# The cap of a 256-step scan, moved from a VectorE min to a Relu of ScalarE

## The chip, the cores and the metric

The kernel runs as one program on the eight cores of one Trainium2 chip, each core on its own batch element, with no traffic between cores. The time is the device time of the slowest core, in microseconds. Before the change it is 837.57 us (median of three runs, 836.94 to 838.21).

## What is computed

A macaron block on x of shape (8, 256, 128): half of a six-layer local-attention stack, then a memory block, then half of a second stack with the same weights. The change touches the memory block alone, whose core is a scan over 256 positions. With k, v and eta known beforehand, each step is

```
def step(M, kv):
    k_t, v_t = kv
    v_pred = jnp.einsum('bf,bfd->bd', k_t, M)
    surprise = jnp.linalg.norm(v_t - v_pred, axis=-1, keepdims=True)
    delta = k_t[:, :, None] * v_t[:, None, :]
    M = M + eta_c[None, :, None] * surprise[:, :, None] * delta
    return (_ln2(M), None)
```

where `_ln2` subtracts the mean of the whole matrix and divides by the root of its variance plus 1e-5. So a step needs two square roots: one for the surprise, one for the normalisation.

## The kernel before

The program is: first stack, middle part, second stack. The middle part prepares per-position factors (functions `mid_start_*`), runs the scan (`scan_dve`, `scan_act`, `scan_pool`, `scan_pe`) and writes the answers (`mid_end_*`). Each core holds every engine's instructions in an order written out by hand, with a semaphore for each dependency.

The scan never forms M in its steps. It carries ten scalars per step, the same in all 128 partitions, in a row `res` (buffer `g.res`, four rows in turn): among them tau (the variance with its epsilon, times a square), X (the squared norm of the value in unnormalised units plus the square of its prediction) and 2P (twice the inner product of value and prediction), and, at `ROOT_AT`, the root of tau. The squared surprise is X - 2P * root(tau), in the units of the carried row. It cannot be negative, but rounding could make it so, so 2P * root(tau) is first limited to X: that is the cap.

One step t of the loop, by engine:

- VectorE: `res` (L570, a multiply and add along ten results) needs the weight row `w_rows` of step t-1 and the polynomial `poly` of step t. Then `fac` (L542, the "bulk": it adds the step's change to the answers of up to 29 later positions). In three steps of sixteen one more piece of the chunk's fold follows (L550, L542 on `m`, L559), in one a reciprocal (L595). Then the cap (L597, `cap`), then the carry of step t+1 (L531, four products written into the PSUM row of coefficients, which needs PE's coefficients of step t+1), then `poly` of step t+1 (L538).
- ScalarE: the root of tau (L678), after `res`; the weight row of step t (L685), after the cap, as the root of X minus the cap, written to 20 places.
- POOL: the products for the coefficients of step t+2 (L773), after the bulk of step t.
- PE: the coefficients of step t+2 (L655, two passes of a float32 matmul with ones), after POOL. Sixteen steps are a chunk; in five steps of a chunk PE also makes a piece of the next change matrix (L621), in three a matmul of the fold.

The step's loop therefore closes in two ways: `res`, root, cap, weight row, `res`; and `res`, root, cap, carry, `poly`, `res`, the second because VectorE runs in order and the carry stands behind the cap. Both wait on ScalarE's root. The weight row that `poly` and the bulk read is that of the step before, so neither waits for the newest one.

Of the kernel before, what the change touches and what calls it, by code (L numbers as in the profile page):

```python
# [102 lines left out]
def build(nc, xT, w_qkv, w_o, w_1, w_2, smalls, scales, mem_w, consts, out, stacks=STACKS):  # L103
    ctx = ExitStack()
    with ctx:
# [6 lines left out]
        def sem(name):  # L112
            return ctx.enter_context(nc.semaphore(name))
# [76 lines left out]

        RESULTS, SLOTS = 10, 4
        ROW = RESULTS * SLOTS
        ONE_AT, ROOT_AT, RESULT_AT = 0, 1, 2
        U_AT, TAU_AT, X_AT, TWICE_P = RESULT_AT + 2, RESULT_AT + 3, RESULT_AT + 7, RESULT_AT + 9
        HUGE = 3e38

        T_S, T_R, T_XS, T_X1, T_X0, T_2VZ, T_P = 3, 5, 19, 21, 24, 35, 37
        BY_CARRY, BORDER, PRODUCTS = 11, 16, 6

        F_ZE, F_Z1, F_VV, F_Z2, ANSWERS, F_V, FACTORS = 1, 8, 9, 10, 12, 16, 20  # L200
# [1 line left out]
        def mid_buffers():  # L202
            alloc = ExitStack()

            def sb(name, shape):
                return alloc.enter_context(nc.sbuf_tensor(name, shape, F32))
            return dict(
                fac=sb("fac", [128, PAIRS_HELD, FACTORS]), w_rows=sb("w_rows", [128, 2 * STEPS + 1, ROW]), carry=sb("carry", [128, SEQ + 1, 2, 2]),
                terms=sb("terms", [128, SEQ + 2, ROW]),
                yn=sb("yn", [128, SEQ]), msq=sb("msq", [128, SEQ]), mlog=sb("mlog", [128, SEQ]), mrs=sb("mrs", [128, 2, SEQ]),  # L210
                neg=sb("neg", [64, 2, SEQ]), qT=sb("qT", [64, SEQ]), vT=sb("vT", [128, SEQ]), mem_T=sb("mem_T", [128, SEQ]),
                ke=sb("ke", [64, PAIRS_HELD, 2]), e32=sb("e32", [64, NCH, ROWS]), va=sb("va", [128, NCH, ROWS]),
                kk=sb("kk", [64, SEQ]), ee=sb("ee", [64, SEQ]), vsq=sb("vsq", [128, SEQ]), ones=sb("ones", [128, 128]),
                na=sb("na", [128, SEQ]), t1=sb("t1", [128, SEQ]), t2=sb("t2", [128, SEQ]), t3=sb("t3", [128, SEQ]), t4=sb("t4", [128, SEQ]),  z1=sb("z1", [128, SEQ]), z2=sb("z2", [128, SEQ]), ze2=sb("ze2", [128, SEQ]), kk2=sb("kk2", [64, SEQ]), ee2=sb("ee2", [64, SEQ]),
                e_rows=sb("e_rows", [128, NCH // TILE_CHUNKS, MEM]), va_rows=sb("va_rows", [128, NCH // TILE_CHUNKS, DIM]),
                gram=sb("gram", [128, NCH // TILE_CHUNKS, 2 * ROWS]), 
                e_scaled=sb("e_scaled", [128, MEM]),
                vv=sb("vv", [128, SEQ]), poly=sb("poly", [128, 2, ROW]), res=sb("res", [128, 4, RESULT_AT + RESULTS]),
                cap=sb("cap", [128, 2]), wc=sb("wc", [128, 2, STEPS]),
                f=sb("f", [128, 2]), f2=sb("f2", [128, 2]), m=sb("m", [64, DIM]),  # L220
            ), alloc

# [8 lines left out]

        root_done = sem("root_done")

        scanned, scan_ready, carry_done, capped, bulk_done = (
            sem("scanned"), sem("scan_ready"), sem("carry_done"), sem("capped"), sem("bulk_done"))
        f_done, wf_done, row_made, yscaled, er_done, m_done, yi_added = (
            sem("f_done"), sem("wf_done"), sem("row_made"), sem("yscaled"), sem("er_done"), sem("m_done"), sem("yi_added"))

# [43 lines left out]

            return 2 * (2 * HALF_WINDOWS * (s + 1) - (s + 1) // HALVES)

        CLEARS, HELD_ZEROS, ZEROS, STARTS_POOL = 11, 11, 16, 2

        def places(*names):

            return {name: n + 1 for n, name in enumerate(names)}

        MD_PE = places("centre", "variance", "k", "v", "q", "sums", "sv", "kk", "vv", "ee", "e_rows", "gram", "va_rows")
        MD_ACT = places("square", "log_both", "scale_both", "log", "scale", "exp_k", "v", "vsq", "e", "va", "e32", "esum", "ee", "exp_q", "ze", "v2",
                        "va_mean", "t9", "vv", "carry", "carry_eps", "gram", "e_rows", "z1_square", "z1_twice", "z2_square", "z2_twice", "va_rows")
        MD_DVE = places("skip", "eta_abs", "eta", "yn", "x", "min_k", "k", "kk", "kk2", "ee2", "min_q", "mean", "t2", "t6", "t8", "t1", "t5", "z1", "z2", "t7", "ze2",
                        "q", "vv_factor", "t4", "z12", "x1_part", "r", "x1", "s", "xs_part", "xs", "first")
# [79 lines left out]
        def mid_start_act(act):  # L375
# [31 lines left out]
            act.wait_ge(zeroed, HELD_ZEROS)  # L407
            act.wait_ge(md_act, MD_ACT["v"])
            act.activation(g.fac[:, 1:SEQ + 1, F_ZE], g.vT[:, :], ACT.Copy, scale=2.0 / MEM_SIZE).then_inc(md_act, 1)
            act.activation(g.fac[:, 1:SEQ, F_V], g.vT[:, 1:], ACT.Copy, scale=2.0).then_inc(md_act, 1)  # L410
            act.wait_ge(md_dve, MD_DVE["mean"])
            act.activation(g.va[:, :, STEPS:], by_chunk(g.na[:, :]), ACT.Copy).then_inc(md_act, 1)
            act.activation(g.t9[:, :], g.na[:, :], ACT.Square, scale=DIM ** -0.5).then_inc(md_act, 1)
# [112 lines left out]
        def carry(dve, t):  # L526

            dve.wait_ge(coef_full, t)
            if t > STEPS and t % STEPS < 2 and t < SEQ:
                dve.wait_ge(units_done, t // STEPS)  # L530
            dve.tensor_tensor(bank_o[t % 2][:, BY_CARRY:BY_CARRY + 32].rearrange("p (a b) -> p a b", b=16)[:, :, 0:8:4],  # L531
                              g.res[:, (t - 1) % 4, U_AT:TAU_AT + 1].unsqueeze(1).to_broadcast([128, 2, 2]), g.carry[:, t, :, :], ALU.mult)\
                .then_inc(carry_done, 1)
# [6 lines left out]
        def scan_dve(dve):  # L540
# [22 lines left out]
            for t in range(1, SEQ + 1):  # L563
                i, c, o = t - 1, t // STEPS, t % STEPS
                now, before = g.res[:, t % 4, :], i // STEPS
                rescale = o == 0 and t < SEQ
                w_row = g.w_rows[:, i % (2 * STEPS), :]

                dve.wait_ge(scan_ready, 2 * t)
                dve.tensor_tensor_scan(now[:, RESULT_AT:], w_row[:, 0:RESULTS], g.poly[:, t % 2, SLOTS - 1:ROW:SLOTS], 0.0, ALU.mult, ALU.add).then_inc(scanned, 1)  # L570
                if t == SEQ:
                    break
                if rescale:

                    w_row = g.w_rows[:, 2 * STEPS, :]
                    dve.wait_ge(wf_done, c)
                    dve.wait_ge(yscaled, c)

                if i % (STEPS // 2) == 0:
                    dve.wait_ge(z_full, 2 * i // STEPS + 1)  # L580
                wait(dve, bulk_done, min(t - 1, SEQ - 2))
                if c >= 1 and o == FOLD_AT[2] + 1:
                    dve.wait_ge(yi_added, c)
                at = t + 1 - STEPS * before
                end = min(STEPS * (before + 2), SEQ + 1)
                if t + 2 < end:
                    rest = g.fac[:, t + 2:end, ANSWERS:ANSWERS + 2]
                    stt(rest, changes(i)[:, at + 1:at + 1 + end - t - 2, :], w_row[:, 1:2], rest, ALU.mult, ALU.add).then_inc(bulk_done, 1)
                if c >= 1 and o in FOLD_AT:
                    if o == FOLD_AT[2]:  # L590
                        dve.wait_ge(bulk_done, t)
                    fold(c)[FOLD_AT.index(o)]()
                if o == FACTOR_AT and c + 1 < NCH:

                    dve.reciprocal(g.f[:, c % 2:c % 2 + 1], g.res[:, (t - 1) % 4, ROOT_AT:ROOT_AT + 1]).then_inc(f_done, 1)  # L595
                dve.wait_ge(root_done, t)
                dve.tensor_tensor_scan(g.cap[:, :], now[:, ONE_AT:TWICE_P + 1:TWICE_P - ONE_AT], now[:, ROOT_AT:X_AT + 1:X_AT - ROOT_AT], HUGE,  # L597
                                       ALU.mult, ALU.min).then_inc(capped, 1)
                carry(dve, t + 1)
                polynomials(dve, t + 1, w_row)  # L600
            dve.wait_ge(root_done, SEQ)
# [70 lines left out]
        def scan_act(act):  # L672
            act.wait_ge(md_dve, STARTS)
            for t in range(SEQ + 1):
# [3 lines left out]
                    act.activation(now[:, ROOT_AT:ROOT_AT + 1], now[:, TAU_AT:TAU_AT + 1], ACT.Sqrt).then_inc(root_done, 1)  # L678
                if t == SEQ:
                    break  # L680
                wait(act, capped, t)
                if t % STEPS == 0:

                    wait(act, wc_done, c - 1)
                act.activation(g.w_rows[:, t % (2 * STEPS), :].rearrange("p (a b) -> p a b", b=SLOTS)[:, :, 1:3],  # L685
                               g.cap[:, 1:2].unsqueeze(2).to_broadcast([128, RESULTS, 2]), ACT.Sqrt, bias=now[:, X_AT:X_AT + 1], scale=-1.0)\
                    .then_inc(scan_ready, 1)

        def zero_held(pool):
# [9 lines left out]
        def scan_pool(pool):  # L699
            pool.wait_ge(x_ready, 2 * STREAMS)  # L700
            for buffer, value in ((g.ones[:, :], 1.0), (g.ke[:, :, :], 0.0), (g.kk[:, 0:1], 0.0), (g.kk2[:, 0:2], 0.0), (g.ze2[:, 0:1], 0.0),
                                  (g.e32[:, :, STEPS:], 1.0), (g.res[:, :, :], 0.0), (g.m[:, :], 0.0), (g.cap[:, :], 0.0)):
                pool.memset(buffer, value).then_inc(cleared, 1)
            pool.wait_ge(cleared, CLEARS - 2)
            pool.memset(g.res[:, 0, TAU_AT:TAU_AT + 1], 1.0).then_inc(cleared, 1)
            pool.memset(g.res[:, :, ONE_AT], 1.0).then_inc(cleared, 1)
            for buffer in (g.terms[:, 0:4, :], g.terms[:, SEQ:, :], g.terms[:, 4:SEQ, 0:ROW:8], g.terms[:, 4:SEQ, 4:ROW:8],
                           g.terms[:, 4:SEQ, 11:30:2]):
                pool.memset(buffer, 0.0).then_inc(zeroed, 1)
# [11 lines left out]
            for part in range(4):  # L721
                mask_rows(0, part)
            pool.wait_ge(zeroed, ZEROS)
            pool.wait_ge(md_act, MD_ACT["v2"])
            pool.wait_ge(md_dve, MD_DVE["z2"])
            pool.tensor_tensor(g.terms[:, 1:SEQ, T_2VZ], g.fac[:, 1:SEQ, F_V], g.z1[:, 1:], ALU.mult).then_inc(start_pool, 1)
            pool.tensor_tensor(g.terms[:, 2:SEQ, T_P], g.fac[:, 2:SEQ, F_V], g.z2[:, 2:], ALU.mult).then_inc(start_pool, 1)
            for part in range(4, 8):
                mask_rows(0, part)
# [831 lines left out]
```

## Time and profile before

| | |
|---|---|
| median of three runs | 837.57 us |
| the profiled execution, its own time | 839.16 us |
| its span, slowest core (core 4) | 837.3 us |
| spans of the eight cores | 830.7 to 837.3 us |
| VectorE busy, share of the span | 598.0 us, 71% |
| ScalarE busy | 517.0 us, 62% |
| PE busy | 733.7 us, 88% |
| scan, from the first `res` to the last | 290.1 to 567.4 us |

Busy times are sums over the whole span, so they mix the two stacks with the scan. The scan is a serial loop: what matters in it is the length of one turn, and a turn is read from the starts of two successive `res` (L570).

### The profile page before, as it was taken

Reading aid. Unit: us, or ns where it says so; the run is one execution under the profiler, and the core shown is the slowest. Engines: PE = TensorE matmul, PEld = TensorE weight load, DVE = VectorE, ACT = ScalarE, POOL = GpSimd, SP = SyncE. Lnnn points to the kernel's source line nnn. Section 1 sums busy time; section 2 is a strip of 40 time slices with the busy share of each in tenths; the row PEclk is TensorE's granted clock in tenths of the full one; section 3 lists DMA queues with packets and bytes.
Section 4 is the critical chain, followed back from the end, with each engine's and each line's share of the span. In section 5 each row is a group of like instructions: output and inputs, shape, how many; then the busy total and the mean of one; then the engine's idle time right before and its main releaser. Section 6 shows DMA issues by size and latency. Waiting matters only on the chain.

```text
span 837.3 us, 24472 instructions; the slowest of 8 cores (830.7 to 837.3 us)
## 1 busy us (share of the span) xinstructions
PE 733.7 (88%) x9157; PEld 522.4 (62%) x9157; DVE 598.0 (71%) x2134; ACT 517.0 (62%) x1244; POOL 343.5 (41%) x615
## 2 busy tenths in 40 slices
PE   6899999899998788888888888889799999899997
PEld 3466666666666466666666666664466666666666
DVE  4576667777772688888888888883577767767773
ACT  3577777777773644444444444443477777777773
POOL 2454544445455732233233222221444545444440
PEclk9799999999999855555555555556899999999999
DMA  5735453535360000000000000000344453535220
GB/s 145 200 104 133 126 146 98 139 102 145 96 175 31 1 0 1 1 0 2 1 1 0 2 0 1 1 1 6 78 110 130 108 148 97 162 98 138 73 57 9
DMA packets 45599, 59.96 MB, mean 72 GB/s; under 512 B 9004, under 2 KB 27560, under 8 KB 45480
## 3 DMA queue, kind: packets, MB, share of 16 engines
q1 hardware_dynamic: 45480, 58.38, 26.0%
q8 instruction: 73, 1.20, 0.6%
q14 instruction: 46, 0.38, 0.2%
HBM read 34.26 MB, written 0.13 MB: 41 GB/s over the span
## 4 chain that ended last, share of the span: by engine, by line
PE 37%; DVE 22%; ACT 19%; issue 12%; SPq 5%; POOL 4%; DMA 2%; ACTq 0%; DVEq 0%; POOLq 0%
PE bank_p L951 6%; DVE poly L538 6%; PE bank_m L1042 5%; SPq L867 5%; PE bank_o L655 5%; PE bank_p L966 4%; DVE res L570 4%; DVE cap L597 3%; ACT L1273 3%; ACT res L678 3%; ACT v_rows L1154 3%; DVE bank_o L531 3%; PE bank_o L1021 2%; PE bank_m L1053 2%; PE bank_t L1004 2%
## 5 line engine op out<-in xcount | busy, mean ns | idle before, releaser
L655 PE MATMUL bank_o<-terms,ones 128*128 128x40 f32 x512 | 165.4, 424 | 35.2 <-POOL terms L773 25.4
L655 PEld LDWEIGHTS bank_o<-terms,ones 128*128 128x128 f32 x512 | 128.1, 311 | 86.7 <-POOL terms L773 61.6
L1488 POOL TENSOR_TENSOR turned<-prod 128x512 f32<-128x512 f32 x96 | 120.4, 1274 | 51.5 <-DVE prod L1324 51.5
L773 POOL TENSOR_TENSOR terms<-fac 128x20 f32<-128x20 f32 x254 | 56.9, 224 | 178.3 <-DVE fac L542 177.1
L951 PE MATMUL bank_p<-wqkv,xs 128*128 128x512 f32 x240 | 123.6, 629 | 5.4 <-DVE prod L1324 3.5
L685 ACT ACTIVATE w_rows<-cap,res 128x20 f32<-128x20 f32 x256 | 80.0, 312 | 71.4 <-DVE cap L597 70.1
L1482 POOL TENSOR_TENSOR diff<-diff,rnorm 128x512 f32<-128x512 f32 x48 | 50.1, 1044 | 135.5 <-DVE diff L1352 135.5
L678 ACT ACTIVATE res<-res 128x1 f32<-128x1 f32 x256 | 51.9, 203 | 78.4 <-DVE res L570 78.4
L1320 DVE TENSOR_TENSOR prod<-bank_p,rots 128x512 f32<-128x512 f32 x96 | 65.6, 683 | 33.0 <-ACT sq L1162 32.7
L1494 POOL TENSOR_TENSOR turned<-turned,rnorm 128x512 f32<-128x512 f32 x48 | 50.1, 1044 | 71.4 <-ACT rnorm L1170 67.7
L951 PEld LDWEIGHTS bank_p<-wqkv,xs 128*128 128x128 f32 x240 | 42.8, 195 | 51.0 <-issue 28.9
L1162 ACT ACTIVATE sq<-bank_p 128x512 f32<-128x512 f32 x96 | 56.8, 592 | 26.4 <-PE bank_p L951 23.8
L538 DVE TENSOR_TENSOR_SCAN poly<-w_rows,bank_o 128x40 f32<-128x40 f32 x256 | 60.4, 236 | 8.8
L966 PE MATMUL bank_p<-const,turned 128*128 128x128 f32 x384 | 56.5, 282 | 10.4 <-ACT v_rows L1154 7.1
L1324 DVE TENSOR_TENSOR prod<-bank_p,rots 128x512 f32<-128x512 f32 x96 | 65.2, 679 | 0.0
L597 DVE TENSOR_TENSOR_SCAN cap<-res 128x2 f32<-128x2 f32 x255 | 50.7, 199 | 19.0 <-ACT res L678 0.3
L1332 DVE TENSOR_REDUCE ssq<-sq 128x8 f32<-128x512 f32 x96 | 61.7, 665 | 0.0
L1021 PEld LDWEIGHTS bank_o<-v,probT 64*32 64x32 f32 x3072 | 33.8, 106 | 37.5 <-issue 35.7
L966 PEld LDWEIGHTS bank_p<-const,turned 128*128 128x128 f32 x384 | 43.9, 144 | 18.3 <-ACT v_rows L1154 13.9
L570 DVE TENSOR_TENSOR_SCAN res<-w_rows,poly 128x10 f32<-128x10 f32 x256 | 45.6, 178 | 8.9
L1042 PE MATMUL bank_m<-oT,wo 128*128 128x128 f32 x384 | 48.8, 280 | 0.0
L531 DVE TENSOR_TENSOR bank_o<-res,carry 128x4 f32<-128x4 f32 x256 | 41.9, 164 | 9.0 <-PE bank_o L655 8.3
(230 smaller groups left out, 1385.5 us busy)
## 6 DMA issues: line engine op xcount, KB each, us to landing
v<-v_rows SPq DMA_DIRECT2D x360, 65.0 KB
wqkv<-in_w_qkv SPq DMA_DIRECT2D x36, 512.0 KB, 4.7
wo<-in_w_o SPq DMA_DIRECT2D x12, 512.0 KB, 5.9
w<-in_w SPq DMA_DIRECT2D x12, 341.0 KB
scale_in<-in_scales SPq DMA_DIRECT2D x12, 128.0 KB, 3.5
w<-in_w SPq DMA_DIRECT2D x12, 128.0 KB
const<-in_consts SPq DMA_DIRECT2D x2, 256.0 KB, 8.2
w<-in_w SPq DMA_DIRECT2D x12, 42.5 KB
```

The lines of the kernel that those rows point to most:

```text
L531: dve.tensor_tensor(bank_o[t % 2][:, BY_CARRY:BY_CARRY + 32].rearrange("p (a b) -> p a b", b=16)[:, :, 0:8:4], g.res[:, (t - 1) % 4, U_AT: ...
L538: dve.tensor_tensor_scan(g.poly[:, t % 2, :], w_row, bank_o[t % 2][:, 0:ROW], 0.0, ALU.mult, ALU.add).then_inc(scan_ready, 1)
L570: dve.tensor_tensor_scan(now[:, RESULT_AT:], w_row[:, 0:RESULTS], g.poly[:, t % 2, SLOTS - 1:ROW:SLOTS], 0.0, ALU.mult, ALU.add).then_inc( ...
L597: dve.tensor_tensor_scan(g.cap[:, :], now[:, ONE_AT:TWICE_P + 1:TWICE_P - ONE_AT], now[:, ROOT_AT:X_AT + 1:X_AT - ROOT_AT], HUGE, ALU.mult ...
L655: pe.matmul(bank_o[t % 2][:, 0:ROW], g.ones[:, :], g.terms[:, t, :], start=True, stop=True).then_inc(coef_full, 1)
L678: act.activation(now[:, ROOT_AT:ROOT_AT + 1], now[:, TAU_AT:TAU_AT + 1], ACT.Sqrt).then_inc(root_done, 1)
L685: act.activation(g.w_rows[:, t % (2 * STEPS), :].rearrange("p (a b) -> p a b", b=SLOTS)[:, :, 1:3], g.cap[:, 1:2].unsqueeze(2).to_broadcas ...
L951: pe.matmul(fill_bank[i][:, :], xs[:, HALF * j:HALF * j + HALF], wqkv[:, p, at:at + GROUP], start=True, stop=True).then_inc(proj_full, 1)
L966: last = pe.transpose(bank_p[n % 2][:, 128 * c:128 * c + 128], turned[:, n, 128 * c:128 * c + 128], ident)
L1042: last = pe.matmul(bank_m[:, 0:HALF], wo[:, p, c, :], oT[:, s % 2, c, :], start=(c == 0), stop=(c == PAIRS - 1))
L1320: dve.tensor_tensor(prod[:, n % 2, 0, :].rearrange("p (h d) -> p h d", d=HEAD_DIM), bank, c_table, ALU.mult).then_inc(prod_done, 1)
L1488: pool.tensor_tensor(turned[:, n, :], prod[:, n % 2, 0, :], prod[:, n % 2, 1, :], ALU.add).then_inc(turned_done, 1)
```

## The change

The cap leaves VectorE. ScalarE makes a Relu between its two roots: it computes max(0, X + root(tau) * (-2P)), with the scale read from `res` at `ROOT_AT` and the bias from `res` at `X_AT`, both one value per partition, into a new one-column buffer `square`. The weight row is then a plain root of `square`, with no bias from `res`. For this the factor behind 2P is made with the other sign (`scale=-2.0` in `mid_start_act`), so the row holds -2P. The constant 1 that the old cap multiplied with leaves the row, and with it one memset. VectorE's carry gets a wait on `scanned`, the semaphore of its own `res`. At t = 0 ScalarE makes one Relu more, ahead of the first weight row.

```
-                dve.wait_ge(root_done, t)
-                dve.tensor_tensor_scan(g.cap[:, :], now[:, ONE_AT:TWICE_P + 1:TWICE_P - ONE_AT], now[:, ROOT_AT:X_AT + 1:X_AT - ROOT_AT], HUGE,
-                                       ALU.mult, ALU.min).then_inc(capped, 1)
                 carry(dve, t + 1)
```
```
             dve.wait_ge(coef_full, t)
+            wait(dve, scanned, t - 1)
```
```
-                wait(act, capped, t)
+                wait(act, root_done, t)
+                act.activation(g.square[:, :], now[:, MINUS_2P:MINUS_2P + 1], ACT.Relu, bias=now[:, X_AT:X_AT + 1], scale=now[:, ROOT_AT:ROOT_AT + 1])\
+                    .then_inc(floored, 1)
+                act.wait_ge(floored, t + 1)
                 if t % STEPS == 0:
 
                     wait(act, wc_done, c - 1)
                 act.activation(g.w_rows[:, t % (2 * STEPS), :].rearrange("p (a b) -> p a b", b=SLOTS)[:, :, 1:3],
-                               g.cap[:, 1:2].unsqueeze(2).to_broadcast([128, RESULTS, 2]), ACT.Sqrt, bias=now[:, X_AT:X_AT + 1], scale=-1.0)\
+                               g.square[:, :].unsqueeze(2).to_broadcast([128, RESULTS, 2]), ACT.Sqrt)\
                     .then_inc(scan_ready, 1)
```
```
-            act.activation(g.fac[:, 1:SEQ, F_V], g.vT[:, 1:], ACT.Copy, scale=2.0).then_inc(md_act, 1)
+            act.activation(g.fac[:, 1:SEQ, F_V], g.vT[:, 1:], ACT.Copy, scale=-2.0).then_inc(md_act, 1)
```

ScalarE's order where the scan begins, before (`fac` and `va_rows` are the last of the preparation, `w_rows` the weight row, `res` the root):

```order
L427 ACTIVATE fac<-z 128x254
L429 ACTIVATE va_rows<-bank_m 128x512 [waits md_pe]
L685 ACTIVATE w_rows<-cap,res 128x10x2 [waits md_dve]
L678 ACTIVATE res<-res 128x1 [waits scanned]
L685 ACTIVATE w_rows<-cap,res 128x10x2 [waits capped]
```

In a step ScalarE waits twice for VectorE: for `res`, then for the cap.

The same place in the changed kernel, whose lines stand a few numbers off:

```order
L428 ACTIVATE va_rows<-bank_m 128x512 [waits md_pe]
L679 ACTIVATE square<-res 128x1 [waits md_dve]
L685 ACTIVATE w_rows<-square 128x10x2 [waits floored]
L675 ACTIVATE res<-res 128x1 [waits scanned]
L679 ACTIVATE square<-res 128x1 [waits root_done]
```

The Relu (L679) stands between the root and the weight row, each of the three waiting for the one before it on the same engine; no table load stands among them.

VectorE's order in a step with a piece of the fold, as the difference of the two (`m` is the held memory, `bank_o` the coefficients that the carry writes into):

```order
 L570 SCALAR_TENSOR_TENSOR res<-w_rows,poly 128x10 [waits scan_ready]
 L542 SCALAR_TENSOR_TENSOR fac<-bank_p,w_rows,fac 128x26x2 [waits bulk_done]
 L542 SCALAR_TENSOR_TENSOR m<-m,f,bank_m 64x128 [waits mp_full]
-L597 SCALAR_TENSOR_TENSOR cap<-res 128x2 [waits root_done]
-L531 TENSOR_TENSOR bank_o<-res,carry 128x2x2 [waits coef_full]
+L531 TENSOR_TENSOR bank_o<-res,carry 128x2x2 [waits scanned,coef_full]
 L538 SCALAR_TENSOR_TENSOR poly<-w_rows,bank_o 128x40 [waits carry_done]
```

The cap and its wait for ScalarE are gone; the carry and `poly` now follow the bulk or the fold at once, and `res` alone still waits for ScalarE.

## Rows read from the trace of the kernel before

**Rows 1.** Busy times by stretch, the scan: engines in order, granted clock, DMA.
```profile
290.00:567.60 277.60, 242.28 (x760) 181.20 (x761) 231.78 (x1336) 131.39 (x510) 84.45 (x369) 0.50 0.00 1
```
**Rows 2.** The chain that ended last, in the scan, its shares by line.
```profile
by line: DVE poly L538 17.2%; PE bank_o L655 13.6%; DVE res L570 12.1%; DVE cap L597 10.5%; ACT res L678 9.0%; issue 8.3%; DVE bank_o L531 7.7%; DVE fac L542 5.3%; PE bank_s L621 5.0%; PE bank_p L621 4.7%; POOL terms L773 2.5%; DVE m L542 1
```
**Rows 3.** Timeline of one free step: start us, us, engine, line, operation.
```profile
443.03 0.18 DVE L570 TENSOR_TENSOR_SCAN res<-w_rows,poly 128x10 f32<-128x10 f32 x1
...
443.12 0.24 DVE L542 SCALAR_TENSOR_TENSOR fac<-bank_p,w_rows,fac 128x34 f32<-128x34 f32 x1
443.24 0.20 ACT L678 ACTIVATE res<-res 128x1 f32<-128x1 f32 x1 [0.25 <-DVE res L570]
...
443.48 0.21 DVE L597 TENSOR_TENSOR_SCAN cap<-res 128x2 f32<-128x2 f32 x1
443.61 0.15 DVE L531 TENSOR_TENSOR bank_o<-res,carry 128x4 f32<-128x4 f32 x1
443.72 0.31 ACT L685 ACTIVATE w_rows<-cap,res 128x20 f32<-128x20 f32 x1 [0.27 <-DVE cap L597]
443.80 0.24 DVE L538 TENSOR_TENSOR_SCAN poly<-w_rows,bank_o 128x40 f32<-128x40 f32 x1
...
444.07 0.18 DVE L570 TENSOR_TENSOR_SCAN res<-w_rows,poly 128x10 f32<-128x10 f32 x1
```
**Rows 4.** The chain by time, three steps around a chunk's border.
```profile
444.07 0.18 DVE res L570
...
445.71 0.85 PE bank_s L621 x2
...
447.66 0.19 DVE res L570
```
**Rows 5.** The chain by time, three steps around a chunk's first piece.
```profile
437.62 0.18 DVE res L570
...
438.98 0.88 PE bank_s L621 x2
...
440.95 0.19 DVE res L570
```
**Rows 6.** All of one line: count, least, median and most ns, first and last start.
```profile
L570 DVE TENSOR_TENSOR_SCAN res<-w_rows,poly x256: 177/178/179, 290.1 to 567.4; 128x10 f32<-128x10 f32 x128
```
**Rows 7.** Timeline of the scan's second `res`.
```profile
292.22 0.18 DVE L570 TENSOR_TENSOR_SCAN res<-w_rows,poly 128x10 f32<-128x10 f32 x1
```
**Rows 8.** Groups of ScalarE by shape: busy us, mean ns, idle before.
```profile
L685 ACT ACTIVATE w_rows<-cap,res 128x20 f32<-128x20 f32 x256 | 80.0, 312 | 71.4 <-DVE cap L597 70.1 <-DVE res L521 1.3
...
L678 ACT ACTIVATE res<-res 128x1 f32<-128x1 f32 x256 | 51.9, 203 | 78.4 <-DVE res L570 78.4
...
L1170 ACT ACTIVATE rnorm<-nlog,const 128x16 f32<-128x16 f32 x48 | 14.8, 307 | 1.7
...
L1167 ACT ACTIVATE nlog<-ssq 128x16 f32<-128x16 f32 x48 | 10.2, 212 | 9.7 <-DVE ssq L1337 9.7
...
L403 ACT ACTIVATE ee<-ke,eta 64x256 f32<-64x256 f32 x1 | 0.5, 507 | 0.0
...
L405 ACT ACTIVATE neg<-neg 64x256 f32<-64x256 f32 x1 | 0.4, 402 | 0.0
```
**Rows 9.** Timeline of ScalarE, from the preparation to the first weight row.
```profile
272.33 0.47 ACT L385 ACTIVATE mlog<-bank_m,const 128x256 f32<-128x256 f32 x1 [0.79 <-PE bank_m L333]
272.83 0.42 ACT L387 ACTIVATE mrs<-mlog 128x256 f32<-128x256 f32 x1
...
275.86 0.36 ACT L395 ACTIVATE vT<-bank_s 128x256 f32<-128x256 f32 x1
276.13 0.36 ACT L396 ACTIVATE vsq<-bank_s 128x256 f32<-128x256 f32 x1
...
287.42 0.31 ACT L685 ACTIVATE w_rows<-cap,res 128x20 f32<-128x20 f32 x1 [1.33 <-DVE res L521]
```
**Rows 10.** Groups of VectorE in the scan, the longest piece of the fold.
```profile
L542 DVE SCALAR_TENSOR_TENSOR m<-m,f,bank_m 64x128 f32<-64x128 f32 x15 | 4.9, 328 | 0.0
```

More of the change, by code:

```diff
@@ L192, in build @@
         ROW = RESULTS * SLOTS
[L193 to L197, printed above, removed]
+        ROOT_AT, RESULT_AT = 0, 1
+        U_AT, TAU_AT, X_AT, MINUS_2P = RESULT_AT + 2, RESULT_AT + 3, RESULT_AT + 7, RESULT_AT + 9
+        T_S, T_R, T_XS, T_X1, T_X0, T_VZ, T_P = 3, 5, 19, 21, 24, 35, 37
         BY_CARRY, BORDER, PRODUCTS = 11, 16, 6
@@ L218, in mid_buffers @@
                 vv=sb("vv", [128, SEQ]), poly=sb("poly", [128, 2, ROW]), res=sb("res", [128, 4, RESULT_AT + RESULTS]),
-                cap=sb("cap", [128, 2]), wc=sb("wc", [128, 2, STEPS]),
+                square=sb("square", [128, 1]), wc=sb("wc", [128, 2, STEPS]),
                 f=sb("f", [128, 2]), f2=sb("f2", [128, 2]), m=sb("m", [64, DIM]),
@@ L232, in build @@
         root_done = sem("root_done")
-        scanned, scan_ready, carry_done, capped, bulk_done = (
-            sem("scanned"), sem("scan_ready"), sem("carry_done"), sem("capped"), sem("bulk_done"))
+        scanned, scan_ready, carry_done, floored, bulk_done = (
+            sem("scanned"), sem("scan_ready"), sem("carry_done"), sem("floored"), sem("bulk_done"))
         f_done, wf_done, row_made, yscaled, er_done, m_done, yi_added = (
@@ L283, in v_copies @@
             return 2 * (2 * HALF_WINDOWS * (s + 1) - (s + 1) // HALVES)
-        CLEARS, HELD_ZEROS, ZEROS, STARTS_POOL = 11, 11, 16, 2
+        CLEARS, HELD_ZEROS, ZEROS, STARTS_POOL = 10, 11, 16, 2
         def places(*names):
@@ L291, in build @@
         MD_PE = places("centre", "variance", "k", "v", "q", "sums", "sv", "kk", "vv", "ee", "e_rows", "gram", "va_rows")
-        MD_ACT = places("square", "log_both", "scale_both", "log", "scale", "exp_k", "v", "vsq", "e", "va", "e32", "esum", "ee", "exp_q", "ze", "v2",
+        MD_ACT = places("square", "log_both", "scale_both", "log", "scale", "exp_k", "v", "vsq", "e", "va", "e32", "esum", "ee", "exp_q", "ze", "v_minus2",
                         "va_mean", "t9", "vv", "carry", "carry_eps", "gram", "e_rows", "z1_square", "z1_twice", "z2_square", "z2_twice", "va_rows")
@@ L701, in scan_pool @@
             for buffer, value in ((g.ones[:, :], 1.0), (g.ke[:, :, :], 0.0), (g.kk[:, 0:1], 0.0), (g.kk2[:, 0:2], 0.0), (g.ze2[:, 0:1], 0.0),
-                                  (g.e32[:, :, STEPS:], 1.0), (g.res[:, :, :], 0.0), (g.m[:, :], 0.0), (g.cap[:, :], 0.0)):
+                                  (g.e32[:, :, STEPS:], 1.0), (g.res[:, :, :], 0.0), (g.m[:, :], 0.0), (g.square[:, :], 0.0)):
                 pool.memset(buffer, value).then_inc(cleared, 1)
-            pool.wait_ge(cleared, CLEARS - 2)
+            pool.wait_ge(cleared, CLEARS - 1)
             pool.memset(g.res[:, 0, TAU_AT:TAU_AT + 1], 1.0).then_inc(cleared, 1)
-            pool.memset(g.res[:, :, ONE_AT], 1.0).then_inc(cleared, 1)
             for buffer in (g.terms[:, 0:4, :], g.terms[:, SEQ:, :], g.terms[:, 4:SEQ, 0:ROW:8], g.terms[:, 4:SEQ, 4:ROW:8],
@@ L723, in scan_pool @@
             pool.wait_ge(zeroed, ZEROS)
-            pool.wait_ge(md_act, MD_ACT["v2"])
+            pool.wait_ge(md_act, MD_ACT["v_minus2"])
             pool.wait_ge(md_dve, MD_DVE["z2"])
-            pool.tensor_tensor(g.terms[:, 1:SEQ, T_2VZ], g.fac[:, 1:SEQ, F_V], g.z1[:, 1:], ALU.mult).then_inc(start_pool, 1)
+            pool.tensor_tensor(g.terms[:, 1:SEQ, T_VZ], g.fac[:, 1:SEQ, F_V], g.z1[:, 1:], ALU.mult).then_inc(start_pool, 1)
             pool.tensor_tensor(g.terms[:, 2:SEQ, T_P], g.fac[:, 2:SEQ, F_V], g.z2[:, 2:], ALU.mult).then_inc(start_pool, 1)
```

## The prediction

> **What bounds the kernel now.** I read the busy times by stretch first: the scan is 277.6 us of the span, PE's granted clock is 0.50 in all of it (the 1.2 GHz level), and no engine is full, VectorE with 231.8 and PE with 242.3 us coming nearest [rows 1]. The reader is to see there that the scan is not short of an engine's time but waits, so next comes the chain. Its shares by line are those of one loop: `poly`, `res`, cap, root and carry, and PE with the coefficients (L655) and the pieces (L621) [rows 2]. The weight row (L685) is not on it at all, which misleads, as the third view shows.
>
> That view is the timeline of one free step [rows 3]. `res` starts at 443.03 and again at 444.07: one turn is 1.04 us. From `res` two branches run over the root (443.24) and the cap (443.48). One goes on to the weight row on ScalarE, 443.72 to 444.03; the other to carry and `poly` on VectorE, which ends at 444.04. They end 0.01 us apart, and the chain names only the later. So the step has two nearly equal limits, and an edit must shorten both to gain and lengthen only one to lose. The branch over ScalarE is 0.178 + 0.203 + 0.21 + 0.312 = 0.903 us of work ([rows 6, 8] for the means, [rows 3] for the cap), so the four joints between its members take 1.04 - 0.903 = 0.137, or 0.034 each.
>
> Two places of a chunk are bound by PE instead. Around the border, three steps take 447.66 - 444.07 = 3.59 us, and a piece of 0.85 us stands on the chain between the two ends [rows 4]. Around the first piece, three steps take 440.95 - 437.62 = 3.33 us [rows 5]. There are 15 of each. The whole scan is 567.4 - 290.1 = 277.3 us [rows 6] with 255 turns; the first is 2.1 us (290.1 to 292.22) and belongs to the preparation [rows 6, 7]. What is left, 277.3 - 2.1 - 15 x 3.59 - 15 x 3.33 = 171.4 us, is 164 free turns of 1.045 us.
>
> **The change part by part.** *VectorE loses the cap.* Its branch is then `res`, bulk, carry, `poly`. In the worst step, with the 0.328 us piece of the fold [rows 10]: the bulk starts 0.09 and ends 0.33 after `res` starts; VectorE's independent neighbours overlap by 0.08 (the carry starts at 443.61, the cap ends at 443.69) [rows 3]; so the piece ends at 0.58, the carry at 0.65, `poly` after a joint at 0.92, and `res` could start at 0.96. The new wait on `scanned` is met 0.21 after `res` starts, while the bulk still runs, so it delays nothing and nobody queues behind it. This branch no longer sets the turn if the other is longer than 0.96.
>
> *ScalarE gets the Relu between its roots.* The new branch is `res`, root, Relu, weight row, `res`: again four joints. Joints within ScalarE are no shorter than those between engines: L387, which needs L385's result, starts at 272.83, 0.03 after L385 ends at 272.80 [rows 9]. Without Relu and weight row the turn is 0.178 + 0.203 + 4 x 0.034 = 0.517 us.
>
> What the two cost hangs on the per-partition operands. L1170 (16 columns, bias from a buffer) takes 307 ns, L1167 (16 columns, none) 212: such an operand is 95 ns. As a scale it is no cheaper: L403 takes 507 and L405 402 at 256 columns, 105 more, though its strided input may have a part in that [rows 8]. The weight row loses one: 312 - 95 = 217 ns. The Relu has two, bias and scale. No row of this trace has an ACTIVATE with two, so its price is bounded: 203 ns of the one-column root, plus 95 if the two are fetched together, plus 190 if one after the other, plus 210 by the dearer row. I take 203 + 190 = 393, since both rows show an operand's price in full and nothing shows one hidden. In sum the roots, the Relu and the row cost what the two roots cost now, one more 203, and p = one operand more: the turn is 0.517 + 0.393 + 0.217 = 1.127 us, which is 1.032 + p with p = 0.095.
>
> The Trainium skill ("ScalarE: Activation LUTs", section "What ACT_TABLE_LOAD costs") puts an ACTIVATE without such operands at 186 ns + 0.833 ns a column, and each operand at about 93. By it the Relu is an estimated 373 and the row 203, the turn 1.093, and the sum +7.9 instead of +14.2 us. The row of the one-column root shows 203 where that gives 187, so the rows decide.
>
> *Sum.* Free turns: 164 x (1.127 - 1.045) = +13.4 us. First-piece places: three turns are now 3.38 against PE's 3.33, 15 x 0.05 = +0.8. Border places: 3.38 against 3.59, PE still ends last, 0; if that cover were gone, three turns would cost 3 x (1.127 - 1.045) = 0.25 more there, 15 x 0.25 = 3.7 us. The first turn: the Relu at t = 0 puts 0.43 us ahead of a weight row that ends at 287.73 [rows 9], while the first `res` starts at 290.1 [rows 6]: 2.4 us of cover, 0. The sign of -2.0 and the memset that falls away: 0 (at most the 0.21 of a cap, once). POOL and PE keep their instructions in number and place. Together **+14.2 us**. The profiled execution took 839.16 us, so it would take 853.4; the median of the runs is 1.6 lower, 837.57, and against it the forecast is **851.8 us**.
>
> **The rivals.** *(a) The two operands of the Relu are fetched together* (p near nothing). Place: L679 of the change; the mechanism is one fetch that serves scale and bias. Then the Relu takes 298 ns and the turn is 1.032: 164 x (1.032 - 1.045) = -2.1, **835.4 us, faster**. It decides from p = 0.013 down. For it: both lie in one row of `res`. Against: an operand costs its 95 ns also where there is only one to fetch and the data beside it is as small, so the fetches do not hide behind the fetch of the data [rows 8]. Chance 0.12.
>
> *(b) ScalarE's own joints vanish.* L396 starts at 276.13, 0.09 before L395 ends at 276.22 [rows 9]; if the two new joints overlapped like that, the turn would be 1.127 - 2 x 0.124 = 0.88, and 164 x (0.88 - 1.045) = -27 gives **about 811**, where PE's 242 of 277 us [rows 1] would be near. Against: L396 does not need L395's result, and where one does (L387) the joint is 0.03. The skill's same section says that back-to-back ACTIVATEs overlap by about 93 ns; this trace agrees for L395 and L396 and does not for the dependent pair, which the three here are. Chance 0.01.
>
> *(c) The weight row does not get shorter* (its 312 ns are the strided, repeated output and not the bias): turn 0.517 + 0.393 + 0.312 = 1.222, +29.0 on the free turns, +5.0 and +1.1 at the two places, **872.7 us**. Against: L1170 has 307 with 16 plain columns and one operand, so the stride costs 5 ns at most [rows 8]. Chance 0.02.
>
> *(d) The second operand costs half* (p = 0.048): turn 1.080, 164 x 0.035 = +5.7, **843.3 us**. For it stands only that the two could overlap in part. Chance 0.05.
>
> *(e) The change does not do what it says*, a table load coming with each Relu: the order of ScalarE shows none between the roots, so I give it nothing. Nor does the cap's share of the chain [rows 2] come off the time: the Relu takes the cap's place in the same loop.
>
> **How the numbers follow.** The forecast has 0.80; the time is its own. Its bounds are the dearer operand (p = 0.105: turn 1.137, 15.1 + 1.2 = +16.3, 853.9). A measurement of this kernel tells about 0.2% (1.7 us) from no change. Faster beyond that is most of (a), whose -2.1 is just over the bound, and (b): 0.10. Within it: the rest of (a): 0.03. Slower: forecast, (c), (d): 0.87. The range that holds 8 in 10 takes in the forecast, its upper bound with 2 us for the joints, and (d): 842 to 856. It leaves out (a), (b) and (c).
>
> **What would show it.** In the changed profile the Relu's group should show a mean near 393 ns and the weight row's near 217; starts of `res` in free steps 1.127 apart, border places still 3.59, first-piece places 3.38. The chain should be `res`, root, Relu, weight row, with `poly` and carry gone from it in free steps, and VectorE idle before `res` for some 0.2 to 0.4 us a step, ended by ScalarE. A Relu of about 300 ns, or a turn under 1.045, proves the step on the operands wrong; a turn of 1.127 with a Relu of less would put the error into the joints. Border places over 3.6 would mean that PE's chain has grown, which nothing here foresees.

## The result, and the profile after

The changed kernel takes 850.90 us (median of four runs, 850.06 to 853.36) against 837.89 us for the kernel before (four runs): the ratio is 1.0161, with a 95% interval of 1.0138 to 1.0185. It is slower by 13.0 us; the forecast was 851.8 us, 14.2 us slower than the 837.57 us that were known then. The profiled execution took 850.62 us. Executions counted as slow, in which cores of one die ran at a lower granted clock, are left out of the medians and ratios given here and below.

The groups of ScalarE by shape, in the changed kernel (busy us, mean ns of one, idle before), answer to [rows 8]:

```profile
L679 ACT ACTIVATE square<-res 128x1 f32<-128x1 f32 x256 | 98.9, 386 | 9.8 <-DVE res L520 1.3
...
L685 ACT ACTIVATE w_rows<-square 128x20 f32<-128x20 f32 x256 | 56.5, 221 | 8.0
L675 ACT ACTIVATE res<-res 128x1 f32<-128x1 f32 x256 | 51.9, 203 | 70.2 <-DVE res L570 70.2
```

A one-column root takes 203 ns, and a one-column Relu with two operands (a bias and a scale read per partition from a buffer) 386. They differ by 183 ns, twice the 91 ns by which the weight row fell, from 312 to 221, when it lost its one operand.

The chain that ended last, in the changed kernel's scan, its shares by line; it answers to [rows 2]:

```profile
by line: ACT square L679 27.8%; ACT w_rows L685 16.1%; ACT res L675 14.9%; DVE res L570 14.4%; issue 13.9%; PE bank_o L652 6.4%; PE bank_s L618 2.3%; PE bank_p L618 2.0%; DVE poly L538 1.5%; DVE bank_o L531 1.3%; POOL terms L778 1.2%; POOL 
```

Before, `poly` and the cap led the list; now three ACTIVATEs and `res` hold 73% of it, and `poly` and the carry have sunk to 1.5 and 1.3%. One step of that chain by time (start us, us, what):

```profile
442.42 0.19 DVE res L570
442.61 0.02 issue
442.64 0.21 ACT res L675
442.85 0.03 issue
442.87 0.40 ACT square L679
...
443.29 0.23 ACT w_rows L685
443.52 0.02 issue
443.54 0.19 DVE res L570
```

`res` starts 1.12 us apart. Each of the three ACTIVATEs starts about 0.03 us after the instruction that it needs has ended, on the same engine as between engines. The same place on VectorE, in its timeline:

```profile
442.42 0.18 DVE L570 TENSOR_TENSOR_SCAN res<-w_rows,poly 128x10 f32<-128x10 f32 x1 [0.40 <-ACT w_rows L685]
442.52 0.26 DVE L542 SCALAR_TENSOR_TENSOR fac<-bank_p,w_rows,fac 128x44 f32<-128x44 f32 x1
442.90 0.20 DVE L531 TENSOR_TENSOR bank_o<-res,carry 128x4 f32<-128x4 f32 x1
443.13 0.24 DVE L538 TENSOR_TENSOR_SCAN poly<-w_rows,bank_o 128x40 f32<-128x40 f32 x1
443.54 0.18 DVE L570 TENSOR_TENSOR_SCAN res<-w_rows,poly 128x10 f32<-128x10 f32 x1 [0.17 <-ACT w_rows L685]
```

VectorE now ends its part early and waits for the weight row. Over all steps the trace shows, for `res` and those waits ahead of it that are longer than 0.15 us:

```profile
L570 DVE TENSOR_TENSOR_SCAN res<-w_rows,poly x256: 177/179/182, 288.0 to 578.9; 128x10 f32<-128x10 f32 x128
its engine sat idle before it (us, times) until:
  ACT w_rows L685: 61.9, 191
```

That is 0.32 us on average in 191 steps. In the kernel before VectorE was idle ahead of `res` for 8.9 us in all, 0.035 a step, which is the joint alone: both branches ended together [rows 3]. The scan is now 578.9 - 288.0 = 290.9 us, 13.6 longer than the 277.3 of [rows 6]. On all eight cores it takes 290.6 to 291.4 us, before 277.2 to 277.6. Outside it nothing moved beyond the spread of the cores in the two profiled executions: it begins at 283.7 to 290.1 us before and 284.8 to 289.0 after, and 267.0 to 270.4 and 266.5 to 272.1 us follow it. Through that spread the times differ by 13.0 us and the scans by 13.6.

The border of a chunk, in the chain by time, answers to [rows 4]:

```profile
449.14 0.18 DVE res L570
...
450.78 0.85 PE bank_s L618 x2
451.63 0.59 PE bank_o L652 x2
...
452.25 0.23 DVE bank_o L531
...
452.77 0.19 DVE res L570
```

Three steps take 3.63 us there, and PE's piece still stands on the way: PE, not ScalarE, ends last in this place, as before (3.59). The 0.04 do not come from PE. The carry (`bank_o`, L531) starts 3.11 us after the first `res` in both kernels; in the kernel before it stands in the chain as

```profile
447.18 0.18 DVE bank_o L531
```

with the next `res` at 447.66 [rows 4]. So the carry is what got longer, 0.23 us of the chain against 0.18.

### The profile page after: what moved, and what is told of

It reads as the page before. It is cut to its first block, busy times and chain, and to the rows that moved or that the text cites. A ratio compares the mean times of both kernels' runs of the same rounds, so it can differ in the third digit from the quotient of the medians.

```text
span 848.8 us, 24697 instructions; the slowest of 8 cores (844.2 to 848.8 us)
## 1 busy us (share of the span) xinstructions
PE 733.9 (86%) x9157; PEld 521.9 (61%) x9157; DVE 559.0 (66%) x1879; ACT 592.4 (70%) x1500; POOL 342.4 (40%) x614
## 4 chain that ended last, share of the span: by engine, by line
ACT 36%; PE 31%; issue 12%; DVE 11%; SPq 4%; POOL 3%; DMA 1%; ACTq 0%; DVEq 0%; POOLq 0%
ACT square L679 10%; PE bank_p L950 6%; ACT w_rows L685 6%; PE bank_m L1041 5%; ACT res L675 5%; DVE res L570 5%; SPq L866 4%; PE bank_p L965 4%; ACT L1272 3%; ACT v_rows L1153 2%; PE bank_m L1052 2%; PE bank_o L652 2%; PE bank_t L1003 2%; PE bank_o L1020 2%; DVE prod L1323 2%
## 5 line engine op out<-in xcount | busy, mean ns | idle before, releaser
L679 ACT ACTIVATE square<-res 128x1 f32<-128x1 f32 x256 | 98.9, 386 | 9.8 <-DVE res L520 1.3
L685 ACT ACTIVATE w_rows<-square 128x20 f32<-128x20 f32 x256 | 56.5, 221 | 8.0
L531 DVE TENSOR_TENSOR bank_o<-res,carry 128x4 f32<-128x4 f32 x256 | 44.5, 174 | 22.0 <-PE bank_o L652 18.3
```

Source lines behind the costliest of these rows:

```text
L679: act.activation(g.square[:, :], now[:, MINUS_2P:MINUS_2P + 1], ACT.Relu, bias=now[:, X_AT:X_AT + 1], scale=now[:, ROOT_AT:ROOT_AT + 1])\
```

## The experiments

Three theories were put against each other. **O**: every operand that an ACTIVATE reads per partition costs it 90 to 95 ns, and the turn follows. **H**: the price is the third ACTIVATE and its joint. **F**: the scale is dear because the same engine wrote it just before.

### The Relu without its scale

```
-  act.activation(g.square[:, :], now[:, MINUS_2P:MINUS_2P + 1], ACT.Relu, bias=now[:, X_AT:X_AT + 1], scale=now[:, ROOT_AT:ROOT_AT + 1])\
+  act.activation(g.square[:, :], now[:, MINUS_2P:MINUS_2P + 1], ACT.Relu, bias=now[:, X_AT:X_AT + 1])\
...
```

> Of the changed kernel the Relu's scale is taken away (it floors X - 2P without the root, so the weights are others). Theory O (every per-partition operand costs ScalarE 90 to 95 ns, and the turn follows one for one): Relu 293 ns, weight row 221, turn 0.517 + 0.293 + 0.221 = 1.03 us, places bound by PE again visible, time 832 to 837, below before by 0 to 5 us. Rival F (the scale is dear because the same engine wrote it just before): Relu nearer 203 to 230 than 293. Rival H (what costs is the third ACTIVATE and its joint, not the operands): Relu stays near 386, time near 851.

Measured: 838.74 us against 840.28 for the kernel before, ratio 0.9982 (0.9963 to 1.0002).

### The Relu without its bias

```
-  act.activation(g.square[:, :], now[:, MINUS_2P:MINUS_2P + 1], ACT.Relu, bias=now[:, X_AT:X_AT + 1], scale=now[:, ROOT_AT:ROOT_AT + 1])\
+  act.activation(g.square[:, :], now[:, ROOT_AT:ROOT_AT + 1], ACT.Relu, scale=now[:, ROOT_AT:ROOT_AT + 1])\
...
```

> Of the changed kernel the Relu's bias is taken away and its input is the root itself (it makes root times root, so the weights are others); the scale is still the root, written just before by the same engine. O: Relu 293 ns, turn 1.03, time 832 to 837, the same as with the bias alone. F: Relu 350 or more, since the fresh operand stays. H: Relu near 386, time near 851.

Measured: 840.40 us against 840.28, ratio 1.0006 (0.9976 to 1.0035).

### The Relu without operands

```
-  act.activation(g.square[:, :], now[:, MINUS_2P:MINUS_2P + 1], ACT.Relu, bias=now[:, X_AT:X_AT + 1], scale=now[:, ROOT_AT:ROOT_AT + 1])\
+  act.activation(g.square[:, :], now[:, X_AT:X_AT + 1], ACT.Relu)\
...
```

> Of the changed kernel the Relu has neither bias nor scale (it floors X alone, so the weights are others); instructions, order and waits stay. O: Relu 203 ns, ScalarE's turn 0.94 us where it binds; PE and the steps with a piece then end last in many steps, so the scan gains less than 255 x 0.18 = 46 us: 275 to 280 us before less 10 to 16, time 822 to 828, faster than both kernels. H: time near 851.

Measured: 830.19 us against 840.28, ratio 0.9886 (0.9830 to 0.9942).

The Relu's group in the three runs, ScalarE's groups from 292 to 560 us of each span; with the bias alone:

```profile
L679 ACT ACTIVATE square<-res 128x1 f32<-128x1 f32 x248 | 73.0, 295 | 8.0
```

with the scale alone:

```profile
L679 ACT ACTIVATE square<-res 128x1 f32<-128x1 f32 x248 | 73.1, 295 | 8.1
```

with neither:

```profile
L679 ACT ACTIVATE square<-res 128x1 f32<-128x1 f32 x253 | 51.3, 203 | 8.0
```

With both it was 386. So 203, 295, 295, 386: one operand costs 92 ns, the second 91, bias and scale alike. F falls, since the scale written one instruction earlier by the same engine costs what the bias does. H falls too: with every instruction, wait and joint still there, the Relu without operands takes no more than a root, and the kernel is faster than before. O's turns came out where ScalarE binds: 1.03 us with one operand, 0.93 to 0.94 with none.

The times of the one-operand kernels were put at 832 to 837 us, 0 to 5 below the kernel before. They came at 838.7 and 840.4, where the kernel before itself took 840.28, so one is 1.5 us below it and the other 0.1 above; neither ratio is clear of noise. Their traces are sharper: the scan takes 566.6 - 291.0 = 275.6 and 564.8 - 288.9 = 275.9 us, some 1.5 less than 277.3. Without operands 822 to 828 was expected, 9.6 to 15.6 us below the 837.57 known then, and 10.1 was measured. But the scan gave back only 8.5 us (277.3 to 268.8), less than the 10 to 16 expected: its turns are near ScalarE's 0.94 in about half of the steps alone.

### One operand more in the kernel before

```
-  act.activation(now[:, ROOT_AT:ROOT_AT + 1], now[:, TAU_AT:TAU_AT + 1], ACT.Sqrt).then_inc(root_done, 1)
+  act.activation(now[:, ROOT_AT:ROOT_AT + 1], now[:, TAU_AT:TAU_AT + 1], ACT.Sqrt, scale=now[:, ONE_AT:ONE_AT + 1]).then_inc(root_done, 1)
```

> The kernel before, with one operand more: the root's scale is the column of ones in res, so nothing computed changes, no ACTIVATE is added and the cap stays on VectorE. O: the root takes 298 ns, both branches of a turn get longer by 0.095, free turns 1.04 to 1.135, 164 x 0.093 = 15 and about 1 to 2 at the pieces: time 852 to 856. H: no change, 838.

Measured: 847.64 us against 840.28, ratio 1.0090 (1.0062 to 1.0118); slower, with no ACTIVATE added and the cap where it was, which H excludes. But the size missed O: about 7.5 us by the ratio (the scan, 576.9 - 291.1 = 285.8 us, is 8.5 longer), where 14 and more were expected. A turn is 1.09 us and not 1.135. The root in this run (groups of ScalarE, 292 to 560 us) and the cap (all of its line: least, median and most ns) tell where:

```profile
L678 ACT ACTIVATE res<-res 128x1 f32<-128x1 f32 x239 | 70.4, 294 | 68.1 <-DVE res L570 68.1
```
```profile
L597 DVE TENSOR_TENSOR_SCAN cap<-res x255: 161/163/164, 291.7 to 576.3; 128x2 f32<-128x2 f32 x128
its engine sat idle before it (us, times) until:
  ACT res L678: 34.9, 180
```

The root did take 91 ns more. The cap took 163 ns, where in a free step of the kernel before it took 210 [rows 3]: 47 ns given back by the next member of the loop. 1.045 + 0.091 - 0.047 = 1.089, which is the turn. What the shorter cap goes with is POOL's work beside it. The free step of the kernel before, whose cap starts at 443.48 and takes 0.21 [rows 3], has

```profile
443.45 0.22 POOL L773 TENSOR_TENSOR terms<-fac 128x20 f32<-128x20 f32 x1 [0.82 <-DVE fac L542]
```

and a step of this run

```profile
440.19 0.22 POOL L773 TENSOR_TENSOR terms<-fac 128x20 f32<-128x20 f32 x1 [0.87 <-DVE fac L542]
440.30 0.16 DVE L597 TENSOR_TENSOR_SCAN cap<-res 128x2 f32<-128x2 f32 x1 [0.18 <-ACT res L678]
```

There the cap follows POOL's start by 0.03 us, here by 0.11. In the kernel before 199 of the 255 caps start 6 to 64 ns after an instruction of POOL and take 173 to 231 ns; 183 of them end 235 to 238 ns after POOL's start, wherever they began. The other 56, which start within 6 ns of POOL's start or more than 90 ns after it, take 143 to 164. In this run the root's 91 ns have moved the cap out of that stretch: none starts in it, and all take 161 to 164, with an idle engine ahead of them or without. No run moved POOL's instruction alone, so that it is what delays VectorE's, and by what means, is not shown.

### One operand more in the changed kernel

```
-  g.square[:, :].unsqueeze(2).to_broadcast([128, RESULTS, 2]), ACT.Sqrt)\
+  g.square[:, :].unsqueeze(2).to_broadcast([128, RESULTS, 2]), ACT.Sqrt, scale=g.ones[:, 0:1])\
...
```

> Of the changed kernel the weight row gets an operand back: its scale is a column of ones, so nothing computed changes. O: weight row 221 + 92 = 313 ns, the turn 1.12 + 0.09 = 1.21 us in every step, border places 3 x 1.21 = 3.64 now bound by ScalarE as well: 254 x 1.212 + 2.1 = 310 us of scan against 291, 18 to 20 us over changed, 33 over before, ratio 1.037 to 1.042. H: no change against changed, 1.016.

Measured: 871.70 us against 838.37, ratio 1.0397 (1.0376 to 1.0419). ScalarE's groups from 292 to 600 us:

```profile
L679 ACT ACTIVATE square<-res 128x1 f32<-128x1 f32 x253 | 97.8, 387 | 8.4
L685 ACT ACTIVATE w_rows<-square,ones 128x20 f32<-128x20 f32 x253 | 79.2, 313 | 8.2
```

The weight row is back at 313, turns are 1.21 to 1.22 us, the border places too, and the scan is 602.2 - 291.7 = 310.5 us. Where one engine's chain sets every turn, a price on it counts one for one in each turn; the 33 us over the kernel before are also about what rival (c) of the prediction would have cost (35).

### One part of the change alone: the carry ahead of the cap

```
             dve.wait_ge(coef_full, t)
+            wait(dve, scanned, t - 1)
...
+                carry(dve, t + 1)
                 dve.wait_ge(root_done, t)
                 dve.tensor_tensor_scan(g.cap[:, :], ...
...
-                carry(dve, t + 1)
                 polynomials(dve, t + 1, w_row)
```

> The kernel before, with one part of the change alone: the carry moves ahead of the cap (with the wait on its own res that this needs), the cap stays on VectorE. If the freed VectorE branch were worth something by itself, free turns go from 1.045 to ScalarE's branch, 1.03, 2 us in all. Against it: the carry waits for PE's coefficients, and the cap, and with it the weight row, now stands behind that wait. In the steps where the coefficients come last (about five of sixteen) I expect 0.1 to 0.15 more: in sum 2 to 8 us slower than before, ratio 1.002 to 1.010.

Measured: 847.00 us against 838.37, ratio 1.0109 (1.0085 to 1.0133): slower, just past the upper end of what was expected. VectorE's timeline of one step, with ScalarE's weight row:

```profile
435.33 0.21 DVE L551 TENSOR_TENSOR e_scaled<-e_rows,bank_t 128x64 f32<-128x64 f32 x1
...
435.68 0.17 DVE L532 TENSOR_TENSOR bank_o<-res,carry 128x4 f32<-128x4 f32 x1
...
435.76 0.15 DVE L599 TENSOR_TENSOR_SCAN cap<-res 128x2 f32<-128x2 f32 x1
...
435.95 0.31 ACT L686 ACTIVATE w_rows<-cap,res 128x20 f32<-128x20 f32 x1 [0.49 <-DVE cap L599]
```

ScalarE's root has ended at 435.46 there; the cap starts at 435.76, behind a carry that began at 435.68, and ScalarE sits idle for 0.49 us. Over the scan ScalarE waits 92.6 us for the cap where it waited 70 before [rows 8]. The steps that got longer are not five of a chunk's sixteen but nine, by 0.06 to 0.10 us each (medians over the chunks). That PE's coefficients hold the carry in all of them is not shown: its waits for PE of more than 0.15 us grew from 6.1 us in all to 17.1. Freeing the carry from the cap is no gain while the cap stays on VectorE.

### One root in place of the Relu and the root

```
-            act.activation(g.fac[:, 1:SEQ, F_V], g.vT[:, 1:], ACT.Copy, scale=-2.0).then_inc(md_act, 1)
+            act.activation(g.fac[:, 1:SEQ, F_V], g.vT[:, 1:], ACT.Copy, scale=-2.0 * (1 - 2.0 ** -18)).then_inc(md_act, 1)
...
-                act.activation(g.square[:, :], now[:, MINUS_2P:MINUS_2P + 1], ACT.Relu, bias=now[:, X_AT:X_AT + 1], scale=now[:, ROOT_AT:ROOT_AT + 1])\
-                    .then_inc(floored, 1)
-                act.wait_ge(floored, t + 1)
...
-                               g.square[:, :].unsqueeze(2).to_broadcast([128, RESULTS, 2]), ACT.Sqrt)\
+                               now[:, MINUS_2P:MINUS_2P + 1].unsqueeze(2).to_broadcast([128, RESULTS, 2]), ACT.Sqrt, bias=now[:, X_AT:X_AT + 1],
+                               scale=now[:, ROOT_AT:ROOT_AT + 1])\
...
```

> Of the changed kernel the Relu goes away and the weight row is one root of root times -2P plus X, with both operands on it. It leaves out the floor at zero; in its place the inner product is taken 4 millionths smaller. O: weight row 203 + 2 x 92 + about 18 for its 20 columns = 405 ns, three joints in place of four, ScalarE's turn 0.178 + 0.203 + 0.405 + 3 x 0.034 = 0.89 us where it binds, 0.23 less than changed; but the kernel with a Relu without operands already had ScalarE's turn at 0.94 in half of its steps and gained 8.5 us on the scan only, since PE and the fold end last in the others, so 1 to 4 us more than that: ratio to before 0.982 to 0.990. H (the third ACTIVATE and its joint are the price, operands are not): turn 0.178 + 0.203 + 0.22 + 3 x 0.034 = 0.70, PE alone binds.

Measured: 828.55 us against 838.37, ratio 0.9880 (0.9854 to 0.9906), in the range expected; faster than both kernels. The weight row with two operands takes 407 ns, and turns bound by ScalarE are 0.89 us. Yet the scan is 555.6 - 289.7 = 265.9 us, only 2.9 less than with the operand-free Relu's 268.8 (288.8 to 557.6), within the 1 to 4 expected. Where the rest went, in its timeline at a step's end:

```profile
438.00 0.65 PE L652 MATMUL bank_o<-terms,ones 128*128 128x40 f32 x2 [0.52 <-POOL terms L776]
...
438.45 0.41 ACT L682 ACTIVATE w_rows<-res 128x20 f32<-128x20 f32 x1
...
438.69 0.17 DVE L531 TENSOR_TENSOR bank_o<-res,carry 128x4 f32<-128x4 f32 x1 [0.36 <-PE bank_o L652]
...
438.90 0.24 DVE L538 TENSOR_TENSOR_SCAN poly<-w_rows,bank_o 128x40 f32<-128x40 f32 x1
439.17 0.18 DVE L570 TENSOR_TENSOR_SCAN res<-w_rows,poly 128x10 f32<-128x10 f32 x1
```

The weight row ends at 438.86, and `res` could follow; it waits for `poly`, which waits for the carry, which waited 0.36 us for PE's coefficients. Over the scan's middle the carry waits for PE for 31.0 us, against 6.1 in the kernel before:

```profile
L531 DVE TENSOR_TENSOR bank_o<-res,carry 128x4 f32<-128x4 f32 x248 | 42.9, 173 | 36.6 <-PE bank_o L652 31.0 <-issue 0.8
```

With ScalarE's branch short, the way over bulk, POOL's products and PE's coefficients ends last in steps like this one.

## Why the prediction held, point by point

- *Two branches end together, and only the longer counts.* Shown: with VectorE's branch shortened and ScalarE's lengthened, the turn went with ScalarE's.
- *The Relu at 393 ns, the weight row at 217.* Measured 386 and 221. The step that mattered, that both operands are paid in full and neither is hidden, was a choice among bounds, with no row of two operands behind it; 203, 295, 295 and 386 show it. Rivals (a) and (d) fail on the same rows: the second operand costs 91 ns, not nothing and not half. The one-operand kernels, which have the turn that (a) named, show what it would have given: a scan some 1.5 us shorter (-2.1 was its sum), in times that cannot be told from the kernel before. Rival (c) fails with the row at 221. The Trainium skill ("ScalarE: Activation LUTs", section "What ACT_TABLE_LOAD costs") has about 93 ns for each operand; the runs show 91 and 92.
- *Joints of 0.034 us, within ScalarE too.* Measured 0.03. Rival (b) fails, and so does (e): ScalarE's trace has no table load in the scan.
- *A free turn of 1.127 us.* Measured 1.120: the Relu was 7 ns cheaper and the row 4 dearer, and the four joints, (1.120 - 0.178 - 0.203 - 0.386 - 0.221) / 4 = 0.033 us, 4 ns cheaper in sum.
- *Border places unchanged at 3.59.* Measured 3.63; this step missed. The prediction took over 3.6 as a sign that PE's chain had grown. It had not: up to the carry it takes 3.11 us in both kernels. The sum put the term at nothing because POOL and PE keep their instructions, but one of POOL's, `wc`, now comes closer to VectorE's carry: at 14 of the 15 borders the carry starts 63 to 77 ns after it and takes 202 to 215 ns, where before it started 152 to 158 ns after and took 170 to 172. At the fifteenth no instruction of POOL starts within 0.24 us ahead of the carry, it takes 171 ns, and the place 3.59 us. The miss is 0.6 us.
- *First-piece places at 3.38.* The turns there are 1.12 each, so 3.36, bound by ScalarE; one such place took 3.58.
- *The sum.* 164 x (1.120 - 1.045) = 12.3, 15 x (3.36 - 3.33) = 0.5 and 0.6 at the borders make 13.4 of the 13.6 us by which the scan grew; +14.2 was forecast. The term that was too big is the free turns', 13.4 in place of 12.3, by the 7 ns of the turn.

The expectations of the kernels that followed were weaker than the prediction: one operand more in the kernel before was put at twice its effect, because a VectorE instruction of the same loop became shorter, and the scan without operands gave back less than expected.

## What to carry to other kernels

Where a loop is serial, count the latency of each link, not the work of the engines: here an engine with a third of its time free made the kernel slower when it took over a link that a fuller engine had. On ScalarE a per-partition bias or scale was 91 to 92 ns of that link each, as much as 45% of a whole one-column root, so moving an operand from one ACTIVATE to another cost nothing and adding one did. When two branches of a loop end within hundredths of a microsecond of each other, the chain names one of them; price both before shortening either, and look for the third, which in the fastest kernel here ran over PE.

## What the runs showed of the hardware that was not expected

The same two-element VectorE scan took 210 ns in a free step of the kernel before and 163 ns when its input came 91 ns later. It is long where it starts 6 to 64 ns after an instruction of POOL, and the four-element carry at the borders got 0.03 to 0.04 us longer where it came 63 to 77 ns after one. A price read from one place in a loop can change when another engine's work moves beside it, though neither of the two waits for the other's result.
